# A three-layer graph attention network: one chunk of 128 edges per gather, straddling chunks kept aside, the layer's loops written out

**Profile.** How to read it: one execution, slowest core, us unless ns; L and a number is a source line. 1 busy time by engine, 2 the same in 40 slices (tenths; PEclk the granted TensorE clock), 3 DMA queues, 4 the chain that set the end, 5 groups by cost and what they waited for, 6 DMA issues and landing times.

```text
span 7210.9 us, 140835 instructions
## 1 busy us (share of the span) xinstructions
PE 4218.4 (59%) x25874; PEld 3578.7 (50%) x25875; DVE 3926.4 (54%) x13919; ACT 1926.2 (27%) x6043; POOL 4809.7 (67%) x5100
## 2 busy tenths in 40 slices
PE   0667777777767644556555555553555655655652
PEld 0666666666666433444444444442444544444441
DVE  4145555555555563555555555554555655655556
ACT  0233333333333312223223223221232232222222
POOL 2476666666666725777777777744777777777762
PEclk9666666666666655666666666665666666666665
DMA  1433333333333202222222222211222222222221
GB/s 53 119 99 99 101 99 101 99 102 99 98 102 100 56 7 54 57 56 58 57 56 58 56 56 58 56 33 34 56 58 56 57 58 56 56 58 56 57 52 36
DMA packets 270914, 482.89 MB, mean 67 GB/s; under 512 B 117877, under 2 KB 158730, under 8 KB 270651
## 3 DMA queue, kind: packets, MB, share of 16 engines
q0 software_dynamic: 163488, 326.43, 19.9%
q1 hardware_dynamic: 105575, 151.78, 7.0%
q10 hardware_dynamic: 1588, 2.40, 0.1%
HBM read 455.77 MB, written 24.41 MB: 67 GB/s over the span
## 4 chain that ended last, share of the span: by engine, by line
POOL 42%; issue 23%; PE 19%; DVE 7%; DVEq 3%; ACT 1%; DMA 1%; ACTq 0%; POOLq 0%; SPq 0%
POOL ring L588 42%; PE bank L789 7%; PE bank L668 5%; PE bank L677 3%; DVEq L1157 2%; DVE hot L1169 2%; PE bank L719 2%; PE bank L700 1%; DVE nodes L1164 1%; PE bank L731 1%; ACT ring L913 1%; DVE nodes L1218 1%; DMA table<-hbuf 0%; DVE nodes L1216 0%; DVE stats L995 0%
## 5 line engine op out<-in xcount | busy, mean ns | idle before, releaser
L588 POOL DMA_INDIRECT ring<-table,ixs x4836 | 4575.7, 946 | 1723.8 <-issue 1521.0
L789 PE MATMUL bank<-ring,hot 128*128 x9672 | 2369.3, 399 | 575.5 <-DVE nodes L1164 321.1
L1164 DVE TENSOR_TENSOR nodes<-nodes,bank 128x134 f32 x4836 | 1412.8, 292 | 2125.1 <-PE bank L789 1629.7
L789 PEld LDWEIGHTS bank<-ring,hot 128*128 128x128 f32 x9672 | 1905.3, 273 | 886.5 <-issue 835.9
L913 ACT ACTIVATE ring<-ring,wcol x4836 | 1456.7, 390 | 137.2 <-DVE ring L1138 132.0
L1169 DVE TENSOR_SCALAR hot<-iota_row,rdcol 128x128 f32<-128x128 f32 x4836 | 1365.2, 303 | 67.8 <-DVE nodes L1149 38.0
L719 PE MATMUL bank<-rdb,identb 128*128 128x128 bf16 x5022 | 729.6, 266 | 1095.6 <-issue 1095.6
L719 PEld LDWEIGHTS bank<-rdb,identb 128*128 x5022 | 492.3, 116 | 1183.3 <-issue 1109.1
L1017 DVE TENSOR_SCALAR hot_t<-bank,iota_col 128x512 bf16<-128x512 f32 (+1 forms) x1296 | 943.2, 728 | 171.7 <-PE bank L719 164.0
L902 ACT ACTIVATE wrow<-diff 62x128 f32<-62x128 f32 x78 | 24.1, 309 | 3421.9 <-DVE diff L1126 3421.9
L731 PEld LDWEIGHTS bank<-dsplit,hot_t 128*128 128x128 bf16 x5022 | 457.2, 111 | 154.0 <-issue 34.0
(11 more groups left out here) (170 smaller groups left out, 1828.6 us busy)
## 6 DMA issues: line engine op xcount, KB each, us to landing
ea<-in_edge_attr SPq DMA_DIRECT2D x197, 512.0 KB
ring<-table,ixs POOLq DMA_INDIRECT x4836
strow<-struct SPq DMA_DIRECT2D x80, 155.0 KB
table<-hbuf SPq DMA_DIRECT2D x3, 3185.0 KB, 18.4
tirow<-tirows SPq DMA_DIRECT2D x54, 93.0 KB
tnat<-tcol SPq DMA_DIRECT2D x195, 12.0 KB
out<-nodes SPq DMA_DIRECT2D x6, 448.0 KB
flags<-perv SPq DMA_DIRECT2D x160, 0.2 KB
```

Source lines behind the costliest of these rows:

```text
L588: p.indirect_dma_start(ring[:, h * G + k, 0:ROW], None, table, bass.IndirectOffsetOnAxis(ixs[:, h, k:k + 1], 0))\
L789: t.matmul(visit_sum(u), hot[:, u % 8, :], ring[:, bass.ds(h * G + q * HG + u, 1), :], start=True, stop=True)\
L1164: v.tensor_tensor(own, own, visit_sum(u), ALU.add)\
```

**Old kernel.**

| | before |
|---|---|
| time, median of 3 runs | 7208.23 us (7197.07 to 7227.59) |
| profiled execution, span | 7210.9 us |
| GpSimd busy | 4809.7 us (67%) |
| TensorE matmul busy | 4218.4 us (59%) |
| VectorE busy | 3926.4 us (54%) |
| ScalarE busy | 1926.2 us (27%) |
| of the chain that ended last: GpSimd / issue / TensorE / VectorE | 42% / 23% / 19% / 7% |
| bytes moved by DMA | 482.89 MB in 270914 packets |

**Reference program.**

```python
def layer(h_in, p):
    Wl, asl, adl, Wel, ael, bl, gl, bel = p
    h = h_in @ Wl
    a = (h @ asl)[src_f] + (h @ adl)[dst_f] + ea_f @ (Wel @ ael)
    a = jnp.where(a > 0, a, 0.2 * a)
    m = jax.ops.segment_max(a, dst_f, num_segments=n)
    ea = jnp.exp(a - m[dst_f])
    denom = jax.ops.segment_sum(ea, dst_f, num_segments=n)
    alpha = ea / denom[dst_f]
    out = jax.ops.segment_sum(h[src_f] * alpha[:, None], dst_f, num_segments=n) + bl
    mu = jnp.mean(out, axis=-1, keepdims=True)
    var = jnp.var(out, axis=-1, keepdims=True)
    out = (out - mu) * jax.lax.rsqrt(var + 1e-05) * gl + bel
    return (out, None)
h, _ = jax.lax.scan(layer, x, (W, att_src, att_dst, W_e, att_edge, bias, ln_gamma, ln_beta))
...
x = _layernorm(x + h, axis=-1)
```

**Patch.** The gathers follow the 1563 chunks, not the 1612 padded visits. Each chunk is summed into the tile of its last row. ScalarE copies each weighed chunk to a second buffer (`xbuf`), into the slot of the tile in which the chunk before it ends, so that what stays in slot t is the chunk in which tile t ends; 48 further visits at the layer's end (`extras`) multiply these kept chunks with one-hots of that tile. The target terms of the straddling edges are added to `dx` in 48 small linked steps at a layer's top. The superblocks are still 62 chunks, 26 of them, the last with 13. The masks of a superblock are remade from integer windows in every layer (`prepare`); the edge terms `tcol` stay in SBUF, so nothing of them goes through DRAM. The centring of the layer norm, its scale and its shift are folded into the weights and the row that is added; the division by the deviation is done where the product leaves PSUM. The combination, the variance, the transposes, the product and the stores of the table go in seven groups of tiles. The self loop's part is read back from the table. All hardware loops are written out as straight code.

```diff
-NVIS = NCH + NT - 1
-NSB = -(-NVIS // 64)
...
-NV = NSB * G
+G = 62
+NSB = -(-NCH // G)
+NX = NT - 1
+VL = NCH + NX
...
-    tnat = nc.dram_tensor("tnat", (NCH, L * P), FP32).ap()
-    struct = nc.dram_tensor("struct", (NV, NFIELD * P), FP32).ap()
-    tirows = nc.dram_tensor("tirows", (NV, L * P), FP32).ap()
...
+        tcol = sb("tcol", [P, NCH, L])
+        dx = sb("dx", [P, NCH])
+        idx = sb("idx", [P, NCH], INT32)
...
+                def gather(l, k):
+                    h = k % 2
+                    for u in range(rows_of(k)):
+                        c = k * G + u
+                        if l == 0 and u == 0:
+                            pool.wait_ge(s["idx_kept"], min((c + G - 1) // (4 * P), (NBLK - 1) // 4) + 1)
+                        if k == 1 and u == 0:
+                            pool.wait_ge(s["tops"], l + 1)
+                        if k >= 2 and u % (G // 2) == 0:
+                            pool.wait_ge(s["summed"], visits(l, k - 2) + u + G // 2)
+                            pool.wait_ge(s["saved"], l * NCH + (k - 2) * G + u + G // 2)
+                        p.indirect_dma_start(ring[:, h * G + u, 0:ROW], None, table,
+                                             bass.IndirectOffsetOnAxis(idx[:, c:c + 1], 0)).then_inc(gathered[h], 16)
...
+                for l in range(L):
+                    pool.wait_ge(s["table_stored"], 16 * NCK * (l + 1))
+                    for k in range(NSB):
+                        gather(l, k)
...
+                def extras(l):
+                    pe.wait_ge(s["saved"], (l + 1) * NCH)
+                    for x in range(NX):
+                        j = NCH + x
...
+                        slot = pe.snap(slots[x % 16], min_val=0, max_val=NT - 1)
+                        t.matmul(visit_sum(j)[:, 0:width(l)], hot[:, j % 8, :], xbuf[:, bass.ds(slot, 1), 0:width(l)],
+                                 start=True, stop=True).then_inc(s["summed"], 1)
...
+                    def weigh(u):
+                        slot = ring[:, h * G + u, 0:D]
+                        a.activation(slot, slot, ACT.Copy, scale=ring[:, h * G + u, C_W:C_W + 1])\
+                            .then_inc(s["weighted"], 1)
+
+                    def save(u, reg):
...
+                        a.activation(xbuf[:, bass.ds(tile, 1), 0:width(l)], ring[:, h * G + u, 0:width(l)], ACT.Copy)\
+                            .then_inc(s["saved"], 1)
...
+                        for b in range(m):
+                            if u0 + b + 4 < n:
+                                weigh(u0 + b + 4)
+                            save(u0 + b, tiles[i % 2][b])
...
+                def prepare(g):
...
+                    link(v.tensor_tensor(ne[0:n, h, :], win[0:n, h, 0:P + 1], win[0:n, h, 1:P + 2], ALU.not_equal))
+                    link(v.tensor_scalar(big[0:n, h, :], ne[0:n, h, :], -BIG, None, ALU.mult))
...
+                    v.tensor_tensor_scan(over_f[0:n, h, :], big[0:n, h, 0:P], big[0:n, h, 0:P], 0.0, ALU.min, ALU.min)
...
+                def layer_top(l):
...
+                    for x in range(NX):
+                        if x % 4 == 0:
+                            v.load(tiles[0], erow[0:1, 0, x:x + 4])
+                        chunk = dve.snap(tiles[0][x % 4], min_val=0, max_val=NCH - 1)
+                        own = dx[:, bass.ds(chunk, 1)]
+                        link(v.tensor_tensor(own, own, dxs[:, x:x + 1], ALU.add))
...
+                def combine(l, c):
...
+                        v.scalar_tensor_tensor(own, own, sm[:, 10, i:i + 1], hold[:, i, :], ALU.mult, ALU.add)\
+                            .then_inc(s["z_made"], 1)
+                    dve.wait_ge(s["z_made"], l * NT + (c + 1) * CT)
+                    variance(tiles_, 0, s["var_made"])
...
+                def keep_h(l, c):
...
+                            v.scalar_tensor_tensor(hnew[:, i, :], psum, rs[:, 2, i:i + 1], bw[:, l, :], ALU.mult, ALU.add)\
+                                .then_inc(s["h_kept"], 1)
```

More of the change, by code:

```diff
@@ L26, with rows_of, batches, width @@
 SLOPE = 0.2
-C_ONE, C_S, C_M, C_T, C_CNT = D, D + 1, D + 1, D + 2, D + 2 + L
+C_S, C_D, C_W, C_M, C_T, C_CNT = D, D + 1, D, D + 1, D + 2, D + 2 + L
 ROW = D + 2
 SLOT = C_CNT + 1
-S_RF, S_RB, S_OF, S_OB, S_RD = range(5)
-NFIELD = 5
 EIW = P + 2 + P
+WIN = P + 2
+HB = G + (NCH - (NSB - 1) * G)
+NCK, CT = 7, 7
+TB = 4
 KE = 8
[L39 to L55, removed]
+NBLK = -(-NCH // P)
+LASTB = NCH - (NBLK - 1) * P
+assert NSB % 2 == 0 and NCK * CT == NT and 2 * G - HB >= NT
+def rows_of(k):
+    return min(G, NCH - k * G)
+def batches(k):
+    n, out = rows_of(k), []
+    for lo in range(0, n, G // 2):
+        hi = min(n, lo + G // 2)
+        out += [(u, min(4, hi - u)) for u in range(lo, hi, 4)]
+    return out
+NBATCH = [len(batches(k)) for k in range(NSB)]
+BATCH0 = [sum(NBATCH[:k]) for k in range(NSB + 1)]
+XBATCH = [(u, min(4, NX - u)) for u in range(0, NX, 4)]
+def width(l):
+    return SLOT if l == 0 else ROW
 class Chain:
-    def __init__(self, eng, sem, base=0):
-        self.eng, self.sem, self.base, self.n = eng, sem, base, 0
+    def __init__(self, eng, sem):
+        self.eng, self.sem, self.n = eng, sem, 0
     def __call__(self, ins):
@@ new lines, in build @@
+        es = sb("es", [P, 2])
+        erow = sb("erow", [1, 2, NX], INT32)
+        ecol = sb("ecol", [P, 1], INT32)
+        xwin = sb("xwin", [NX, EIW], INT32)
+        xrd = sb("xrd", [NX, P])
+        xrdb = sb("xrdb", [P, P], BF16)
+        xrdcol = sb("xrdcol", [P, NX])
+        dxs = sb("dxs", [P, NX])
+        win = sb("win", [G, 2, WIN], INT32)
+        ne = sb("ne", [G, 2, P + 1])
+        big = sb("big", [G, 2, P + 1])
+        over_f = sb("over_f", [G, 2, P])
+        over_b = sb("over_b", [G, 2, P])
@@ new lines, in build @@
+        rdb = sb("rdb", [P, 2, P], BF16)
+        flags = sb("flags", [1, 2, 2, G])
+        snode = sb("snode", [P, NT])
+        dnode = sb("dnode", [P, NT])
+        dsplit = sb("dsplit", [P, NT, 3], BF16)
+        drest = sb("drest", [P, 2, NT])
+        dedge = sb("dedge", [P, G])
+        dpt = sb("dpt", [P, G])
+        td = sb("td", [P, 2, G])
+        scol = sb("scol", [P, G])
+        lcol = sb("lcol", [P, G])
+        fmax = sb("fmax", [G, P])
+        fmax2 = sb("fmax2", [G, P])
+        bmax = sb("bmax", [G, P])
@@ new lines, in build @@
+        segmax = sb("segmax", [G, P])
+        lastmax = sb("lastmax", [G, P])
+        diff = sb("diff", [G, P])
+        wrow = sb("wrow", [G, P])
+        crow = sb("crow", [1, 2, G + 1])
+        brow = sb("brow", [1, 2, G + 1])
+        drop = sb("drop", [1, 2])
+        ones_row = sb("ones_row", [1, P])
+        fcol = sb("fcol", [P, 1])
+        sm = sb("sm", [P, 12, NT])
+        rs = sb("rs", [P, 7, NT])
+        tm = sb("tm", [P, L, NT])
+        stats = sb("stats", [P, NT, 6])
+        mv = sb("mv", [P, NT, 2])
@@ new lines, in build, with sup, visits, d_batch @@
+        s = {n: sem(n) for n in names}
+        win_loaded = [s["win_loaded0"], s["win_loaded1"]]
+        x_loaded = [sem(f"x_loaded{c}") for c in range(NCK)]
+        ea_loaded = [s["ea_loaded0"], s["ea_loaded1"]]
+        gathered = [s["gathered0"], s["gathered1"]]
+        def sup(l, k):
+            return l * NSB + k
+        def visits(l, k):
+            return l * VL + k * G
+        def d_batch(l, k, i):
+            return l * (BATCH0[NSB] + len(XBATCH)) + (i if k == 0 else len(XBATCH) + BATCH0[k] + i)
@@ new lines, in superblock @@
+                    ahead = NBATCH[k + 1] if k + 1 < NSB else 0
+                    for i, (u0, m) in enumerate(batches(k)):
+                        if i < ahead:
+                            start_d(l, k + 1, i)
+                        for u in range(u0, u0 + m):
+                            j = k * G + u
+                            pe.wait_ge(s["hot_made"], l * VL + j + 1)
+                            pe.wait_ge(s["weighted"], l * NCH + j + 1)
+                            if j % 2 == 0 and j >= 2:
+                                pe.wait_ge(s["acc_done"], l * VL + j - 2)
+                            t.matmul(visit_sum(j)[:, 0:width(l)], hot[:, j % 8, :], ring[:, h * G + u, 0:width(l)],
+                                     start=True, stop=True).then_inc(s["summed"], 1)
+                        if 0 < i <= ahead:
+                            pick(l, k + 1, i - 1)
+                        if l == 0 and i < ahead:
+                            if i == 0 and k:
+                                pe.wait_ge(s["carry_used"], k)
+                            q = BATCH0[k + 1] + i
+                            turn_group(q)
+                            if i:
+                                t_product(q - 1)
@@ new lines, in _ @@
+                pe.wait_ge(s["w_loaded"], 64)
+                for l in range(L):
+                    for j in range(3):
+                        col = 2 * l + j if j < 2 else 2 * L + l
+                        last = t.matmul(banks[7][:, col:col + 1], wts[:, j // 2, l, :],
```

(143 more changed lines are left out.)

1666 lines of the change are left out of this document (640 added, 1026 removed).

**Forecast.** GpSimd's gathers were to bound the later layers, with the first layer near their pace. Terms: 140 + 2000 + 200 + 1951 + 200 + 1951 + 210 = 6652 us; predicted 6650 us, between 6400 and 6950.

**Outcome.** The edit saved 8.9% of the run time.

The changed kernel takes 6575.55 us, the median of four runs (6564.59 to 6582.75), where the kernel before takes 7208.24 us. The ratio is 0.9111 with a 95% interval of 0.909 to 0.9132: faster by 633 us.

What follows compares the result with a forecast made beforehand.

Steps and rivals of the forecast that it cites:

- The later layers: Layers two and three: gathers set the pace, 49 fewer save 61 us each if consumers keep up, giving 1951 us each.
- ScalarE's doubled work: Layers two and three: weighing plus copy about 0.6 us a chunk, 37 us a superblock, staying under the gathers' 77 us.
- The time ahead of the first gather: Prologue, 282 us before: loses the stored masks and shrinks to about 140 us.
- The first layer: First layer's gathers: pace comes near the gathers', 1.28 us each, 2000 us in place of 2252.
- vanished loop restarts: First layer: with the DRAM trips also gone, their loss brings the pace near the gathers', 1.28 us each.
- each stretch between layers: The two stretches from one layer's gathers to the next layer's: 200 us taken for each.
- the tail: After the last gather, 202 us before: stays at 210 us.
- a saving of 30 us and 25 us given back: Between layers: grouped work saves perhaps 30 us, the 48 late visits give about 25 us back.

**Why the prediction was right, and where its terms were off.**

The forecast was 6650 us, between 6400 and 6950; it was 74 us too high, with errors of both signs.

**The main cause.** The change shortens the profiled span from 7210.9 to 6580.9 us. The largest piece is the block of masks ahead of the input's load. Before, the masks were made, stored, and the input loaded only at 198.7 us, so that the first gather started at 282.5 us and the first visit's product at 418.8; after, they are at 50.6 and 172.4 us, 232 and 246 us sooner. The kernel before with only its mask block shortened, by buffers that let the second half's masks be made early, issued that load 25 us sooner and ended 17 us sooner by the trace and 23 by the medians. That this holds for the whole 232 us is carried over from those 25. The change both drops the mask block and issues the input's load ahead of everything else; no run moves the load alone, so how the 232 us divide between the two is not shown. Next comes the writing out of the loops: alone it took the kernel before to 6997.25 us, 215 us less by the trace, 135 in the first layer and 59 between layers. Third is the count of gathers, 1563 for 1612: with 49 put back into each layer the changed kernel took 6700.69 us, 125 more by the medians and 131 by the trace, 129 of these in the two later layers.

**The later layers: right.** I took a gather every 1.248 us, 1951 us a layer, with the consumers keeping up; measured are 1954.2 and 1955.1 us. My working had a slip: 81 gathers in 100 us, read as 1.24 us each, make 1999 us for 1612 and not the 2012 that I wrote, which is 1.248 us each. The starts of the first and last gather gave 2014.9 and 2014.5 us in the kernel before, so the figure that I used was near, but it did not come from the reading that I gave for it. ScalarE's doubled work is free there: a kernel without its 4689 copies took 6575.27 us, the changed one 6575.55 us.

**The time ahead of the first gather: right in kind, mis-sized.** "Shrinks to about 140 us" was 50.6 us. I took only the stored masks away and left the input's load, the transforms and the table's store behind one another. The new code issues the input's loads at the start, transforms each group of seven tiles as it lands and stores the table group by group: with one transfer for each in place of seven, the first gather starts at 67.6 us.

**The first layer: the step that failed.** I put it at 2000 us because "vanished loop restarts" would bring its pace near the gathers'. It took 2075.6 us, 1.328 us a gather where I had 1.28. The waits for issue that I read as restarts were still there in the kernel before when every loop was written out, 217.2 us in a stretch of 1500 us where it had been 231.4. They stand at the load of 31 tile numbers into TensorE's registers, 7.3 us each, which the trace has as a row of its own. The written-out loops helped in other places, at the superblock's start and in the ring's release, and 2116.3 us for 1612 visits is 1.313 us a visit, already close to the changed kernel's pace. The changed code loads four registers at a time (about 1.0 us each), and TensorE's wait for issue at that place falls to under 8 us in the 1500 us. Yet the pace did not improve, since other things filled the room: in those 1500 us TensorE is busy 1204 us with 8014 matmuls, where the written-out kernel was busy 1109 us with 8346, at a granted clock of 0.66 in place of 0.70, and it waits 148 us ahead of the visits' products for VectorE and ScalarE in place of 65.

So the first layer is held by its consumers and not by the gathers. 49 more gathers lengthen it by 8 us; a first gather 17 us later leaves its end at 2126 us. Half of the edge features' transposes left out, with ScalarE's copies of them, shortens it by 36 us; ScalarE's copies of the weighed chunks are not what holds it (3 us). In stretches with a granted clock of 1.00 the consumers take 0.85 us a visit, well under the 1.25 us of a gather; in stretches at 0.50 they take 1.40 or 1.56 us, with or without ScalarE's copies, and 1.30 or 1.45 us with half of the transposes. So the layer falls behind its gathers where the clock is at 1.2 GHz, and in the chain of maxima between superblocks, where no visit is summed. No run holds the clock at one level, so how the remaining 85 us above a gather-bound layer divide between the half clock, the chain of maxima and the handing over between engines stays open.

**Between the layers and at the end.** I gave each stretch between layers 200 us and the tail 210; measured are 205.1, 152.1 and 188.2 us. The second is the mis-sized one: it is 57.7 us shorter than before, where I had a saving of 30 us and 25 us given back. The 48 late visits did cost TensorE 25 to 26 us a layer. Storing the table whole lengthens the two stretches by 13.9 and 16.9 us, and the written-out loops alone took 14.7 us off the second; what saves the rest was not separated. The first is the longer because the first layer's consumers are further behind at the last gather: GpSimd then waits 138.8 us for the self loops' factors, and 84.6 us after the second layer.

The terms miss by -89.4 (ahead), +75.6 (first layer), +5.1 and -47.9 (between), +3.2 and +4.1 (later layers) and -21.8 us (tail), in all -71.1 us on a sum of 6652, which gives the span of 6580.9 us. That the total was close is luck: the two largest errors cancel.

The written-out gain has a rule beside it: the Trainium skill, in "Runtime: NRT & Kernel Launch", section "Instruction fetch mechanics", says that "Branching breaks sequential prefetch." The runs agree in sign, 215 us less over 38 loops, and no run here separates a fetch from the rest of what a loop costs. The same section puts a load into registers at about 200 ns for each register even in bulk; the 7.3 us for 31, read from SBUF, are 236 ns each, so the trace roughly agrees.

**What to carry to other kernels.**

Cut the span at the starts and ends of the stream that paces it, and size each stretch by itself; the largest gain here lay ahead of the first gather, which a look at the busiest engine does not show. A wait for issue at a loop's head can be the instruction behind the head: look for rows of the queues, such as register loads, before it is called a restart, and load few registers at a time. Where the paced stream waits for a buffer, the releaser that the profile names is only the last of several; take it away and see whether another ends the same wait.

**What the runs showed of the hardware that was not expected.**

- A gather of 128 rows of 130 numbers keeps GpSimd busy 0.94 us, and the next starts 1.25 us after it; over a later layer that spacing is 1.251 us in loops, 1.253 in straight code and 1.253 with 49 gathers more a layer.
- Loading tile numbers into registers costs 7.3 us for 31, 3.4 us for 15 or 16 (VectorE, L1157) and about 1.0 us for four.
- With every loop written out the kernel before executes 100237 instructions in place of 140835.
- Two queues storing masks side by side took 14 to 22 us a store where one queue took 9 to 13 us: the first half's five stores were issued from 65 to 108 us on one queue and from 66 to 110 us on two.
- In the first layer the granted clock moves between 0.50 and 1.00 within one superblock. In the changed kernel it is 0.50 from 1160 to 1170 us, in the chain of maxima, with TensorE busy for 2.7 of the 10 us, and 1.00 from 1090 to 1110 us among the visits, with TensorE busy for 17.2 of those 20 us; then it falls and stays at 0.50 from 1115 to 1150 us, with TensorE busy for 29.2 of the 35. By the Trainium skill, "TensorE: Matmul & The Clock Gate", Part 1 on the clock gate, the array's clock has two levels, 1.2 and 2.4 GHz, and none between while one core works; the stretches at 0.50 and 1.00 agree, and the values between, such as the mean of 0.66, are averages over both.
- From 3000 to 4000 us, in a later layer, the mean granted clock was 0.64 before and 0.52 after, and in both kernels a gather started every 1.25 us: there the half clock cost nothing.
